# Up weights of a tile's two experts copied side by side ahead of TensorE

## The diff under test

For each tile, while TensorE works on the one before, the up weights of its two experts are copied into one place where each row of 128 inputs has both experts' columns side by side: ScalarE copies the first expert's high and low parts (two copies of 128 x 512), GpSimd the second's high part (128 x 1024 with both projections over eight slices), VectorE the second's low part (128 x 1024). Even tiles use the shared experts' columns of up_hl, which the expert stage doesn't read, odd tiles a new tile, pair_up. TensorE then makes one product of 512 columns and one of 256 per 128 rows in place of two of 256 and two of 128. The order of the two routing weights moves to GpSimd, in the routing stage, four tiles at a time; left is written into sum_t.

```diff
+            def staged(u, i, l):
+                own = slice(i * H, (i + 1) * H)
+                if u:
+                    return pair_up[:, :, l, :, own]
+                both = up_hl[:, l, 0:KD * UP].rearrange("p (d n) -> p d n", n=UP)[:, :, 0:2 * W2]
+                return both.rearrange("p d (w n) -> p d w n", w=2)[:, :, :, SH + i * H:SH + (i + 1) * H]
+            def staged_columns(u, d):
+                if u:
+                    return pair_up[:, d, :, :, :]
+                both = up_hl[:, :, d * UP:d * UP + 2 * W2].rearrange("p l (w n) -> p l w n", w=2)
+                return both[:, :, :, SH:W2]
+            def expert_columns(l, of):
+                both = up_hl[:, l, 0:KD * UP].rearrange("p (d n) -> p d n", n=UP)[:, :, 0:2 * W2]
+                return both.rearrange("p d (w n) -> p d w n", w=2)[:, :, :, bass.ds(of, H)]
...
+            def order_weights(g):                     # GpSimd, routing stage, per group of four tiles
+                n = in_group(g)
+                one, two = probs[:, 0, 0:n], probs[:, 1, 0:n]
+                pool.wait_ge(S["probs_ready"], g + 1)
...
+            def stage_second(j, c):                   # GpSimd, between the gather and the scatter
+                t = j * 4 + c
...
+                wait(pool, S["up2_done"], t - 1)
+                pool.sem_inc(S["copies_begun"], 1)
+                pool.tensor_copy(staged(c % 2, 1, 0), expert_columns(0, of[1])).then_inc(S["second_staged"], 1)
...
+            def stage_first(j, c):                    # ScalarE, behind x_hi
+                t = j * 4 + c
...
+                wait(act, S["up2_done"], t - 1)
+                act.sem_inc(S["stagings_begun"], 1)
+                for l in range(2):
+                    last = act.activation(staged(c % 2, 0, l), expert_columns(l, of[0]), ACT.Copy)
+                last.then_inc(S["first_staged"], 1)
...
+            def stage_low(j, c):                      # VectorE, behind x_lo and the weights
+                t = j * 4 + c
...
+                wait(dve, S["up2_done"], t - 1)
+                dve.sem_inc(S["low_begun"], 1)
+                dve.tensor_copy(staged(c % 2, 1, 1), expert_columns(1, of[1])).then_inc(S["low_staged"], 1)
...
             def weights(j, c):
...
-                dve.tensor_tensor(out=swap[:, u, 0:1], in0=rows_t[:, u, D + 2:D + 3], in1=rows_t[:, u, D + 3:D + 4],
-                                  op=ALU.is_lt)
...
+                dve.tensor_copy(w_two[:, v, :], rows_t[:, u, D:D + 2]).then_inc(S["w_ready"], 1)
...
-            def expert_up(j, c, of):
+            def expert_up(j, c):
                 t, u = j * 4 + c, c % 2
                 pe.wait_ge(S["xlo_ready"], t + 1)
                 wait(pe, S["h_ready"], t)
+                pe.wait_ge(S["first_staged"], t + 1)
+                pe.wait_ge(S["second_staged"], t + 1)
+                pe.wait_ge(S["low_staged"], t + 1)
                 for d in range(KD):
-                    both = up_hl[:, :, d * UP:d * UP + 2 * W2].rearrange("p l (w n) -> p l w n", w=2)
-                    for i in range(2):
-                        own = both[:, :, :, bass.ds(of[i], H)]
-                        to = pu[:, 0, i * 2 * P:(i + 1) * 2 * P]
-                        pe.matmul(to, x_hi[:, u, d, :], own, start=d == 0 and i == 0, stop=False,
-                                  skip_group_check=True)
-                        mm = pe.matmul(to[:, 0:P], x_lo[:, u, d, :], own[:, 0, :, :], start=False,
-                                       stop=d == KD - 1, skip_group_check=True)
+                    own = staged_columns(u, d)
+                    pe.matmul(pu[:, 0, :], x_hi[:, u, d, :], own, start=d == 0, stop=False, skip_group_check=True)
+                    mm = pe.matmul(pu[:, 0, 0:2 * P], x_lo[:, u, d, :], own[:, 0, :, :], start=False,
+                                   stop=d == KD - 1, skip_group_check=True)
                 mm.then_inc(S["up2_done"], 1)
```

More of the change, by code:

```diff
@@ L53 @@
 GROUPS = -(-TL // GROUP)
-EXPERT_STEPS = 4
+EXPERT_STEPS = 2
 CAP = 80
@@ L211, in build @@
                 chosen = tile(route, "chosen", [P, GROUP, 4])
+                probs = tile(route, "probs", [P, 2, GROUP])
+                swap = tile(route, "swap", [P, 3, GROUP])
                 pair = tile(route, "pair", [P, 3, GROUP])
@@ L248, in build @@
                 x_lo = tile(expert, "x_lo", [P, 2, KD, P], f32r)
-                left = tile(expert, "left", [P, D])
                 sum_t = tile(expert, "sum_t", [P, 2, D])
@@ L258, in build @@
                 w_two = tile(expert, "w_two", [P, 4, 2])
-                swap = tile(expert, "swap", [P, 2, 3])
+                pair_up = tile(expert, "pair_up", [P, KD, 2, 2, P], f32r)
                 tok_T = tile(expert, "tok_T", [P, P], i32)
@@ L281, in build @@
             rows_done xhi_ready xlo_ready up2_done h_ready tanh2_ready glu2_ready gt2_done ghi2_ready glo2_ready
-            down2_done left_ready sum_ready w_ready
+            down2_done left_ready sum_ready w_ready probs_ready stagings_begun first_staged second_staged low_begun low_staged
             chosen_stored list_written vector_step pool_step""".split()
@@ L609, in gather_acc @@
                     bounds_check=CH * P - 1, oob_is_err=False).then_inc(acc_loaded[c % 2], 16)
+            def order_weights(g):
+                n = in_group(g)
+                one, two = probs[:, 0, 0:n], probs[:, 1, 0:n]
+                pool.wait_ge(S["probs_ready"], g + 1)
+                pool.tensor_tensor(out=swap[:, 2, 0:n], in0=one, in1=two, op=ALU.add)
+                order.done(pool.tensor_tensor(out=swap[:, 1, 0:n], in0=one, in1=two, op=ALU.subtract))
+                order.wait()
+                order.done(pool.tensor_tensor(out=swap[:, 1, 0:n], in0=swap[:, 0, 0:n], in1=swap[:, 1, 0:n],
+                                              op=ALU.mult))
+                order.wait()
+                order.done(pool.tensor_tensor(out=chosen[:, 0:n, 0], in0=swap[:, 1, 0:n], in1=two, op=ALU.add))
+                order.wait()
+                pool.tensor_tensor(out=chosen[:, 0:n, 1], in0=swap[:, 2, 0:n], in1=chosen[:, 0:n, 0],
+                                   op=ALU.subtract).then_inc(S["chosen_ready"], 1)
             def count(g):
@@ L663, in route_step @@
                     count(j + (c - 4) // GROUP)
+                    order_weights(j + (c - 4) // GROUP)
                 for i in range(GROUP):
@@ L708, in _ @@
             with pool.Fori(0, ROUTE_LOOP) as j:
-                order.enter(j, 4 + 3)
+                order.enter(j, 4 + 3 + 3)
                 for v in range(4):
@@ L741, in gather_rows @@
                     bounds_check=N - 1, oob_is_err=False).then_inc(rows_loaded[u], 16)
+            pool.wait_ge(S["tab_loaded"], 16)
+            pairs = [pool.alloc_register(f"second_of{i}") for i in range(4)]
+            def stage_second(j, c):
+                t = j * 4 + c
+                pool.load(pairs, tile_tab[0:1, bass.ds(t * 4, 4)])
+                of = [pool.snap(pairs[i], min_val=0, max_val=(NE - 1) * H) for i in range(2)]
+                wait(pool, S["up2_done"], t - 1)
+                pool.sem_inc(S["copies_begun"], 1)
+                pool.tensor_copy(staged(c % 2, 1, 0), expert_columns(0, of[1])).then_inc(S["second_staged"], 1)
             def add_sum(j, c):
@@ L759, in expert_step @@
                     gather_rows(j, c + 2)
+                if is_tile(j, c + 1, BT):
+                    stage_second(j, c + 1)
                 if is_tile(j, c - 3, BT):
@@ L959, in _ @@
                 act.wait_ge(z_stored[u], 16 * TURNS[u])
+            act.wait_ge(S["tab_loaded"], 16)
+            pairs = [act.alloc_register(f"first_of{i}") for i in range(4)]
+            def stage_first(j, c):
+                t = j * 4 + c
+                act.load(pairs, tile_tab[0:1, bass.ds(t * 4, 4)])
+                of = [act.snap(pairs[i], min_val=0, max_val=(NE - 1) * H) for i in range(2)]
+                wait(act, S["up2_done"], t - 1)
[3 more added lines that the diff above has]
+                last.then_inc(S["first_staged"], 1)
             def left_of(j, c):
@@ L964, in left_of @@
                 act.wait_ge(S["w_ready"], t + 1)
-                wait(act, S["sum_ready"], t)
-                act.activation(left[:, :], dp[:, :], ACT.Identity, scale=w_two[:, c % 4, 0:1]
+                wait(act, sum_added[c % 2], (j * 2 + c // 2) * 16)
+                act.activation(sum_t[:, c % 2, :], dp[:, :], ACT.Identity, scale=w_two[:, c % 4, 0:1]
                                ).then_inc(S["left_ready"], 1)
@@ L986, in tanh2_of @@
                 wait(act, S["glu2_ready"], t)
-                act.activation(th_e[:, :, :], h_t[:, :, 0, :], ACT.Tanh, scale=0.5).then_inc(S["tanh2_ready"], 1)
+                act.activation(th_e[:, :, :], h_t[:, 0, :, :], ACT.Tanh, scale=0.5).then_inc(S["tanh2_ready"], 1)
             def expert_step(j, c):
@@ L993, in expert_step @@
                     xT(j, c + 1)
+                    stage_first(j, c + 1)
```

(38 more changed lines are left out.)

## The program it belongs to

```python
h = x @ W                                            # x: layernorm of the rows
e = exp(-leaky_relu(al[src] + ar[dst]))
h_prime = segment_sum(e * h[dst], src) / (rowsum + EPS)
x = x + elu(h_prime)
...
scores = softmax(x @ gate_w + gate_b)                # x: layernorm of the rows
weights, indices = top_k(scores, 2)
p1, p2 = x @ w1[e] + b1[e], x @ w2[e] + b2[e]        # 1024 -> 64 each, per expert e
routed = sum(weights * (silu(p1) * p2 @ w3[e] + b3[e]))
x = x + shared + routed
```

## The kernel as it stood

| what | value |
|---|---|
| median of 3 runs | 2539.04 us (2536.61 to 2539.22) |
| profiled execution, its time and its span | 2539.61 us, 2537.7 us |
| busy over the span | PE 91%, DVE 71%, POOL 45%, ACT 43% |
| chain, by engine | PE 69%, issue 12%, DVE 11% |
| chain, the expert stage's up products | PE pu L1649 11%, L1651 4% |
| granted TensorE clock | 0.975 |
| one expert tile, means on DVE | sum_t 1284 ns, h_t 287 ns twice and 421 ns, g_lo 409 ns, glu_e 292 ns, glu_two 430 ns, weights 150, 152, 153, 220 and 159 ns |
| one expert tile, means on ACT | left 1116 ns, x_hi 1019 ns, g_hi 384 ns, th_e 312 ns |
| one expert tile, means on POOL | scatter of the sum 1599 ns, gather of rows 1090 ns, index copies 745 and 199 ns |
| a 512-column product of the expert stage, on the chain | 0.23 us |
| idle of DVE per expert tile ahead of sum_t, on ACT's left | 106.4 us over 91 tiles |

### Profiler output for the unedited kernel

The page is one execution under the profiler, slowest core; times in us unless marked ns, Lnnn a source line. Parts: engine busy times, 40 slices in busy tenths (PEclk is TensorE's granted clock), DMA queues, the critical chain, the costliest instruction groups (busy, mean ns, idle before and its releaser), DMA issues.

```text
span 2537.7 us, 51191 instructions
## 1 busy us (share of the span) xinstructions
PE 2311.3 (91%) x14017; PEld 2026.8 (80%) x14018; DVE 1813.5 (71%) x5448; ACT 1101.2 (43%) x1696; POOL 1152.9 (45%) x1329
## 2 busy tenths in 40 slices
PE   3999999999999999936888888888599999999997
PEld 2888888888888888825777777777499999999996
DVE  7666666666666666526899999898477777777775
ACT  3223223222232323226777777777144444444442
POOL 5555555555555555421344444443244444444443
PEclk9999999999999999978999999999799999999998
DMA  5344445555555555547787878787444677776530
GB/s 192 119 135 141 142 131 139 144 150 151 143 141 154 158 153 147 133 138 243 243 248 242 242 242 244 235 244 206 127 77 95 154 157 153 156 156 144 106 62 3
DMA packets 182988, 405.23 MB, mean 160 GB/s; under 512 B 74410, under 2 KB 89454, under 8 KB 182634
## 3 DMA queue, kind: packets, MB, share of 16 engines
q0 software_dynamic: 83248, 206.89, 34.4%
q1 hardware_dynamic: 99706, 197.94, 24.4%
HBM read 249.76 MB, written 227.80 MB: 188 GB/s over the span
## 4 chain that ended last, share of the span: by engine, by line
PE 69%; issue 12%; DVE 11%; DMA 3%; POOL 2%; ACT 1%; DVEq 1%; SPq 0%; POOLq 0%
PE hp L1491 34%; PE pu L1649 11%; PE agg L1509 5%; PE pu L1651 4%; PE tp L1637 4%; DVE x L1165 3%; PE dp L1675 2%; PE tg L1676 2%; PE dp L1676 2%; PE tg L1675 2%; DVE xnT_lo L1196 2%; PE pu L1660 1%; POOL r_std L634 1%; DVE x L1170 1%; DVE glu_t L1188 1%
## 5 line engine op out<-in xcount | busy, mean ns | idle before, releaser
L1491 PE MATMUL hp<-w_hi,aggT_hi 128*128 128x512 f32 x1264 | 404.4, 401 | 0.0
L1649 PE MATMUL pu<-up_hl,x_hi 128*128 x1680 | 401.7, 336 | 0.7 <-DVE h_t L1437 0.7
L1491 PE MATMUL hp<-w_hi,aggT_lo 128*128 128x512 f32 x1264 | 397.3, 395 | 0.0
L1491 PE MATMUL hp<-w_lo,aggT_hi 128*128 128x512 f32 x1264 | 397.1, 395 | 0.0
L1651 PE MATMUL pu<-up_hl,x_lo 128*128 x1680 | 374.2, 223 | 0.0
L1651 PEld LDWEIGHTS pu<-up_hl,x_lo 128*128 128x128 f32 x1680 | 322.8, 192 | 0.0
L1649 PEld LDWEIGHTS pu<-up_hl,x_hi 128*128 128x128 f32 x1680 | 317.3, 189 | 1.2 <-issue 1.1
L752 POOL DMA_INDIRECT out<-sum_t,put x105 | 167.8, 1598 | 285.1 <-DVE w_two L1414 200.6
L1491 PEld LDWEIGHTS hp<-w_lo,aggT_hi 128*128 128x128 f32 x1264 | 237.5, 188 | 57.7
L1491 PEld LDWEIGHTS hp<-w_hi,aggT_lo 128*128 128x128 f32 x1264 | 237.5, 188 | 57.3
L1491 PEld LDWEIGHTS hp<-w_hi,aggT_hi 128*128 128x128 f32 x1264 | 232.1, 189 | 50.1
(11 more groups left out here) (229 smaller groups left out, 5509.5 us busy)
## 6 DMA issues: line engine op xcount, KB each, us to landing
acc<-result SPq DMA_DIRECT2D x79, 520.0 KB, 5.1
x_in<-in_x SPq DMA_DIRECT2D x79, 512.0 KB, 4.1
normed<-xn SPq DMA_DIRECT2D x78, 512.0 KB, 3.7
out<-z_t SPq DMA_DIRECT2D x78, 512.0 KB
up_raw<-in_up SPq DMA_DIRECT2D x38, 136.0 KB, 4.8
src_keys<-in_keys SPq DMA_DIRECT2D x79, 64.0 KB, 3.0
w_raw<-in_w SPq DMA_DIRECT2D x8, 512.0 KB, 10.0
second_d<-first SPq DMA_DIRECT2D x1, 4096.0 KB, 13.1
```

The costliest lines, as they stand in the source:

```text
L1491: mm = pe.matmul(out_ap[:, c0:c1], left, right[:, c0:c1], start=s, stop=e)
L1649: pe.matmul(to, x_hi[:, u, d, :], own, start=d == 0 and i == 0, stop=False, skip_group_check=True)
```

## On the chip

The kernel now needs 1.6% more time.

The kernel after takes 2579.76 us (median of 4 runs, 2577.36 to 2583.43), the one before 2538.61 us beside it: a ratio of 1.0162, 95% interval 1.0149 to 1.0175, so 41 us slower.

A forecast was written before the change was run, and what follows sets the result against it. VectorE and TensorE together were to set an expert-stage period near 5.95 us: 0.65 us less in 105 tiles, 68 us, against about 3 us more in the routing stage, giving 2475 us, range 2440 to 2527 us.

The forecast's parts named there:

- TensorE's gain: Expert stage: up products take 0.35 us in place of 0.46 us, eight times, 0.9 us less, TensorE's tile 5.7 us.
- at most 95: Expert stage: upper limit in us of the gain from TensorE's shorter tile, over 105 tiles.
- between half and all of 1.23 us: Expert stage, VectorE: estimated time of its added 1,024-column copy, against 1.23 us for a two-input operation of that size.
- 5.2 us a tile: Expert stage, VectorE: sum of its mean times before; after the change 5.1 to 5.7 us, with gaps 5.3 to 6.0.
- about 4 us: Expert stage, ScalarE: its time goes from 2.8 to about 4 us, which was said to fit.
- GpSimd's sum: Expert stage, GpSimd: its time goes from 3.6 us to between 5 and 6 us.
- The strongest way to slower: Expert stage: GpSimd's copy takes 3.03 us, its tile 6.95 us becomes the period, 2575 us; slower by over 0.2% had chance 0.10.
- its 3 us: Routing stage: moving the weights' order there costs about 3 us.

## Looking back

### Why the prediction was wrong

The prediction was 2475 us, 0.65 us less in each of 105 expert tiles, from wider products on TensorE. The kernel became 41 us slower, 2579.76 us. The main cause: GpSimd, with the copy and its register load in its in-order stream, needs 7.03 us a tile and sets the period in place of TensorE's 6.6. With the copy and the load left out the kernel took 2464.22 us; with the load alone left out, by a fixed address, 2492.70 us.

- **TensorE's gain was sized right.** The forecast was 0.35 us per 128 inputs, products starting 0.23 and 0.12 us apart, and a tile of 5.7 us. In the trace after, the products start 0.24 and 0.11 us apart:

```profile
2204.24 0.40 PE L1715 MATMUL pu<-up_hl,x_hi 128*128 128x512 f32 x1
2204.48 0.28 PE L1716 MATMUL pu<-up_hl,x_lo 128*128 128x256 f32 x1
2204.59 0.39 PE L1715 MATMUL pu<-up_hl,x_hi 128*128 128x512 f32 x1
```

  With GpSimd's copy and load left out the stage ran at 5.81 us a tile, 81 us shorter than before; the forecast had at most 95.
- **VectorE was about right, but not alone.** Its copy was put between half and all of 1.23 us. Left to itself it takes 0.69 us. In the kernel after its mean is 1.22 us into one of the two places and 1.08 into the other, because it meets GpSimd's. Its means before were given as 5.2 us a tile, but add up to 5.5: one of the two first h_t operations, 0.29 us, is missing. ScalarE was put at about 4 us; its two copies took 1.05 us each, so that its means add up to 4.9. Neither set the pace of the kernel after.
- **The step that failed is GpSimd's sum: "from 3.6 us to between 5 and 6".** It added up busy means and left out the idle time that an in-order stream has between its own instructions. The work was less than forecast, 3.6 us and a copy of 1.05. The trace after has the idle time: 0.90 us between the index copy and the gather that uses it, 0.99 us between the other index copy and the scatter, 0.66 us between the gather and the copy. The trace before already showed the first of them, 0.88 us put down to GpSimd's own index copy, beside a wait for VectorE that hid how full GpSimd was:

```profile
2200.87 0.74 POOL L735 COPY take<-tok_T 128x1 int32 x1
2202.49 1.05 POOL L738 DMA_INDIRECT rows_t<-normed,take  x1 [0.88 <-POOL take L735]
...
2206.22 1.60 POOL L752 DMA_INDIRECT out<-sum_t,put  x1 [2.47 <-DVE w_two L1414]
```

  The stream without a collision takes 6.55 us, as the run with VectorE's copy left out shows. That is 0.05 us under TensorE's old 6.6: the whole gain is gone before anything collides. The kernel before with GpSimd's copy and load added stayed at 2535.66 us, for the same reason: 6.5 fits under 6.6.
- **The collision makes it slower than before.** The forecast gave nothing for engines that hold each other up. VectorE's copy from SBUF to SBUF and GpSimd's operations do. In one tile of the trace after VectorE's starts 0.06 us behind GpSimd's and ends 0.55 us after it (1.53 us in place of 0.69), and GpSimd's next index copy takes 0.64 us in place of 0.18. This is what lifts 6.55 to 7.03 us. With VectorE's copy left out the kernel took 2531.68 us; with an operation of the same 0.69 us in its place that reads PSUM, 2529.83 us, and the index copy stayed at 0.18 us, though in 40 tiles the operation ran beside GpSimd's copy. So it is the meeting, not VectorE's time. The Trainium skill, page "SBUF — State Buffer", section "SBUF: two separate sides", says that VectorE and GpSimd share a pair of ports that is an exclusive lock, taken for a whole instruction, which a VectorE copy of float32 within SBUF also takes. The trace agrees with it: VectorE's copy ended 0.54 to 0.55 us behind GpSimd's in all 63 tiles where it started 0.03 to 0.47 us behind it. So does the run with the PSUM operand.
- **The strongest way to slower named the right engine and the wrong price.** It had GpSimd's tile at 6.95 us by a copy of 3.03 us, the time of an operation with two inputs. It put the kernel at 2575 us, close to what was measured, but by luck: the copy takes 1.05 us, and gaps, register load and collision make up the rest.
- **The register load costs more than its time.** GpSimd loads the expert's address between the gather and the copy. In the trace after, the load starts at 2204.96 us, beside the gather, and takes 1.53 us, to 0.34 us past the gather's end (2206.16 us); 0.32 us later the copy begins. With a fixed address the copy starts 0.01 us after the gather and the kernel takes 2492.70 us. Not all of these 87 us are the load itself: the copy comes earlier and then misses VectorE's, too.
- **Moving the weights' order cost 5 to 12 us, not 3.** The forecast gave no working for its 3 us. The five small operations per group of four tiles stand ahead of GpSimd's list scatter, and VectorE waits for that scatter's landing: 12.3 us in all against 1.0 before, and 12 us more in the routing stage; in the four other kernels with the same operations it was 5.4 to 8.7 us more. With the order back on VectorE the routing stage is as before (627.9 us against 627.8) and the kernel takes 2569.76 us.

The account of the expert stage by those runs: 81 us less by wider products (685.3 to 604.3 us, GpSimd's copy and load left out), 66 to 68 us back by GpSimd's stream with both in it and no collision (to 670.6 and 672.4 us), 42 to 44 us more by the collision (to 714.2 us): 29 us longer. The two profiled executions are 44 us apart (2581.7 and 2537.7 us), and the other 15 us lie ahead of the stage, 12 of them in the routing stage; the medians are 41 us apart. With the fixed address the stage took 633.5 us, so of GpSimd's 66 to 68 us some 37 to 39 go with the load and 29 with the copy. That is an estimate: it takes the collision to be gone with the fixed address, and no run left out the load alone with the collision as it was, or the copy alone.

### What to carry to other kernels

Before work goes to an engine that looks half idle, add up its in-order stream for one tile from the timeline, idle time behind its own instructions included, and not its busy means; if that stream reaches the new period, the engine is full. GpSimd had the least busy time of the four engines in the stage, 455 of 714 us, and set its pace. Don't place a VectorE copy within SBUF beside GpSimd's work where a tile's period hangs on GpSimd: a source in PSUM, or an order in which they miss each other, keeps them apart. An operation that is put ahead of a transfer delays all that waits for its landing, also on an engine that the operation was to relieve.

### What the runs showed of the hardware

- A GpSimd copy of 128 x 1,024 float32 values from strips of 64 columns takes 1.05 us; an operation with two inputs of that size took 3.03 us in the kernel before.
- VectorE's copy of the same size takes 0.69 us alone. In the 63 tiles where it started 0.03 to 0.47 us behind GpSimd's it took 1.13 to 1.56 us and always ended 0.54 to 0.55 us behind it. VectorE's copy of two columns, 0.16 us alone, took 1.06 us when it started 0.02 us behind GpSimd's. An operation of 0.69 us that reads PSUM was not held up beside GpSimd's copy, in 40 tiles.
- Between GpSimd's index copy and the indirect transfer that uses it GpSimd stood idle for 0.88 us in a tile of the kernel before and for 0.90 to 1.00 us in the tiles shown of the kernel after.
- GpSimd's register load takes between 0.32 and 1.57 us (median 1.53 us). The 77 of 105 that took over 1.4 us ended 0.30 to 0.37 us behind the end of the transfer instruction ahead of them, about the time that the shortest ones take in all.
